# Flamingo block: a reordered beginning and reordered last weighings

## The chip, the cores and the metric

One Trainium2 chip, all 8 cores. The four batches of 256 tokens are cut into 8 pieces of 128 tokens, one for each core; every core projects keys and values of the whole context for itself, and the cores don't exchange anything. The metric is the device time of the slowest core in microseconds, as the median of 3 runs.

## The reference, cut to what matters

```python
x = x + tanh(g_xattn) * xattn(layernorm(x), ctx)      # ctx: 4 x 1601 = 6404 rows of 256
x = x + tanh(g_ffn)   * ffn(layernorm(x))

def xattn(x, cond):                 # 16 heads of 16
    q = (x @ Wq + bq) / 4
    k, v = split(cond @ Wkv + bkv)
    q, k = int8(q, per head and token), int8(k, per head and token)
    v = int8(v, per column over all rows)
    attn = uint8(softmax(q @ k.T), per row)
    return (attn @ v) @ Wp + bp

def ffn(h):                         # 64 experts of 64, top 8, and a shared expert
    return sum_e share[e] * down_e(silu(gate_e(h)) * up_e(h)) + sigmoid(h @ g) * shared(h)
```

int8 and uint8 stand for a division by a scale, a rounding and a multiplication back (`_fq_sym`, `_fq_unsigned`).

## The kernel before, in words

Instructions stand in a program of their own for each engine (`block.sync`, `gpsimd`, `scalar`, `tensor`, `vector`), which run in order and wait on semaphores. The order is written out by hand.

**Stage 1, keys and values.** The context comes in 13 chunks of 512 rows (the last one 260), already transposed by the host. ScalarE (ACT) casts each chunk to the high part (`split_high`, L541), VectorE (DVE) and GpSimd (POOL) each subtract it from one half for the low part (`split_low`, L1027 and L436). TensorE (PE) multiplies in three products per 128-deep slice (`product`, L82; `project_k`, L710; `project_v`, L748). The K bias is added by a matmul of `ones` with `bk3`, whose rows 0 to 2 hold the bias in three bf16 parts (`add_bias`, L727), while all other rows are 0. DVE finds the scale of each head and token and rounds to integers (`quantise`, L1071: `amax`, scale, `kinv`, `kint`, `kq`). POOL splits the scaled keys into bf16 parts (`split_keys`, L442), PE transposes them (`turn_keys`, L761), ACT takes them out of PSUM (`take_turned`, L554). SyncE (SP) puts three heads straight into the three slots of `kT` (`near`, L359) and stores the rest in DRAM, from where `load_head` (L368) brings it later. Rows of a slot that a head doesn't fill must be 0: `kT`, `qT` and `q0` are cleared at the start, all by POOL (L430 to L434, L456). Chunk 0 is treated apart, in `pk_first`: its first half is loaded ahead, and in `project_k(0)` PE makes tiles 0 and 2, adds both biases, then makes tiles 1 and 3.

PE's order by chunk (L777 to L806): K of chunk c, in places a small product for q, V of chunk c-1, the transposes of an earlier chunk's keys. `project_k(c)` waits for `k_taken` of chunk c-1, that is for DVE's `kint`. DVE's order (L1033 to L1126): low parts, the bias parts (L1040 to L1050), low part of chunk 1, `weights_low(1)`, `identb`, and then chunk by chunk `quantise`, `v_maxima` and the low part of a chunk two ahead. `normalise_x` (statistics of x, L1055) stands in chunk 0, `finish_h` in chunk 1. Between these two ACT takes a root (L575). On PE the transposes of `h` stand between K of chunk 2 and V of chunk 1 (L780).

**Stage 2, attention**, head by head: scores on PE (L840), copies with row maxima on DVE (L1141), exponentials to uint8 on ACT (L623), transposes of the packed bytes on PE (L868), unpacking to bf16 on POOL (L508), weighing of v on PE (`weigh`, L871). The last three heads, 13 to 15, are drained in an order of their own (L920 to L945): the unpackings are shared out, `unpack14` and L1172 on DVE, L512 and L515 on POOL, L660 on ACT. `weigh` goes through four groups of the context in the order of `ORDER14` and `ORDER15`. `stay_awake(n)` (L915) issues n matmuls of `ones` on `ones` whose result nobody reads.

**Stage 3**, projection, second layernorm, router, and 17 steps of expert groups, the weights split on ACT, DVE and POOL. It begins when DVE has normalised the sums (`on`, L1185).

## Time and profile before

| | us |
|---|---|
| median of 3 runs (lowest, highest) | 305.12 (303.86, 306.02) |
| the profiled execution | 304.21 |
| its span on the slowest core, 7 | 302.4 |
| spans of all cores | 300.2 to 302.4 |
| PE, DVE, ACT, POOL busy on core 7 | 266.4, 258.1, 210.5, 212.5 |

The profile follows one execution; the span runs from the first to the last instruction of a core. PE is TensorE's matmuls, PEld its weight loads. An entry such as [2.50 <-DVE kint L1085] behind an instruction says that its engine sat idle for 2.50 us before it, and what ended that. PEclk is the granted clock of TensorE as a share of 2.4 GHz. A matmul's duration reaches beyond the start of the next one, since matmuls are pipelined.

### The profile page before, as it was taken

How to read it: one execution, taken by the hardware profiler on the slowest of the kernel's cores; microseconds unless marked ns; L12 is line 12 of the kernel's file. 1: busy time of each engine (PE TensorE's matmuls, PEld its weight loads, DVE VectorE, ACT ScalarE, POOL GpSimd, SP SyncE). 2: the span in 40 equal slices, each digit the busy share in tenths (PEclk: the TensorE clock that was granted, in tenths of full speed). 3: DMA queues.
4: the chain of work that ended last, by engine and by line, in shares of the span. 5: the costliest groups of instructions: out<-in, count | busy, mean ns of one | idle time of the engine just before them, and what ended most of it. 6: DMA issues, size and time to landing. Idle time of an engine off the chain costs nothing.

```text
span 302.4 us, 6386 instructions; the slowest of 8 cores (300.2 to 302.4 us)
## 1 busy us (share of the span) xinstructions
PE 266.4 (88%) x2566; PEld 204.6 (68%) x2566; DVE 258.1 (85%) x425; ACT 210.5 (70%) x202; POOL 212.5 (70%) x163
## 2 busy tenths in 40 slices
PE   0496899999999998988788888888888998899996
PEld 0495788888888886654555555555555797688885
DVE  1869997999999889999999999999999986676641
ACT  3414334444544458899999999999999895866631
POOL 9629677677767668889988888888888965222220
PEclk9998899999999999999999999999999999999999
DMA  5999336333255423786688894454400029993000
GB/s 123 275 358 293 29 104 175 110 105 101 67 168 133 125 63 80 134 135 117 170 186 191 184 198 85 81 85 85 81 2 0 2 65 285 318 355 157 1 1 17
DMA packets 22404, 39.66 MB, mean 131 GB/s; under 512 B 4195, under 2 KB 16886, under 8 KB 21750
## 3 DMA queue, kind: packets, MB, share of 16 engines
q1 hardware_dynamic: 14342, 32.03, 43.8%
q10 hardware_dynamic: 8032, 7.23, 7.7%
q8 instruction: 20, 0.33, 0.5%
q14 instruction: 10, 0.08, 0.1%
HBM read 29.11 MB, written 8.32 MB: 124 GB/s over the span
## 4 chain that ended last, share of the span: by engine, by line
PE 44%; DVE 43%; ACT 6%; POOL 3%; DMA 2%; issue 2%; SPq 1%; DVEq 0%; POOLq 0%; ACTq 0%
DVE s L1141 31%; PE pt L770 5%; PE pacc L1003 5%; ACT e L623 4%; PE pk L85 3%; PE pk L86 3%; PE pk L87 3%; PE pv L85 3%; PE pv L86 3%; PE pv L87 3%; PE pgu L85 2%; PE pgu L87 2%; PE pgu L86 2%; POOL pT L508 2%; DMA vT<-in_ctx 2%
## 5 line engine op out<-in xcount | busy, mean ns | idle before, releaser
L1141 DVE TENSOR_SCALAR_CACHE_REDUCE s<-ps 128x1024 f32<-128x1024 f32 (+2 forms) x112 | 116.9, 1106 | 1.2 <-PE ps L840 1.1
L508 POOL TENSOR_SCALAR pT<-words 128x2048 bf16<-128x2048 uint8 (+1 forms) x56 | 87.3, 1577 | 7.9 <-ACT words L630 6.3
L623 ACT ACTIVATE e<-s,bias,sq 128x6404 uint8<-128x6404 f32 x15 | 86.0, 5730 | 1.1
L840 PE MATMUL ps<-kT,qT 128*128 128x512 bf16 (+2 forms) x208 | 61.9, 374 | 11.3 <-DVE s L1141 7.2
L551 ACT ACTIVATE vT<-pv,bv 128x512 f32<-128x512 f32 (+1 forms) x25 | 15.7, 677 | 43.4 <-PE pv L87 43.4
L449 POOL TENSOR_TENSOR kr<-kq 128x1024 f32<-128x1024 f32 (+1 forms) x13 | 24.3, 1873 | 26.0 <-DVE kq L1092 26.0
L85 PE MATMUL pk<-wkv_hi,ctx_hi 128*128 128x256 f32 x94 | 31.2, 331 | 3.4 <-DVE kint L1085 3.4
L840 PEld LDWEIGHTS ps<-kT,qT 128*128 128x128 bf16 x208 | 13.6, 97 | 28.9 <-DVE s L1141 25.8
L885 PEld LDWEIGHTS po<-v,pT 128*128 128x128 bf16 (+1 forms) x832 | 26.7, 96 | 9.2 <-POOL pT L508 6.1
L535 POOL TENSOR_TENSOR act_in<-gu,share 128x256 f32<-128x256 f32 (+1 forms) x17 | 10.1, 595 | 29.4 <-DVE gu L1225 29.3
L885 PE MATMUL po<-v,pT 128*128 128x16 bf16 (+1 forms) x832 | 28.3, 170 | 1.4 <-POOL pT L508 0.7
L452 POOL TENSOR_TENSOR klo<-kr 128x1024 bf16<-128x1024 f32 (+1 forms) x13 | 28.0, 2152 | 1.0
L868 PEld LDWEIGHTS pw<-ident,e 128*128 128x128 f32 x184 | 22.6, 141 | 8.5 <-issue 0.5
L868 PE MATMUL pw<-ident,e 128*128 128x128 f32 x184 | 27.7, 273 | 0.0
L86 PE MATMUL pk<-wkv_lo,ctx_hi 128*128 128x256 f32 x94 | 27.1, 289 | 0.0
L87 PE MATMUL pk<-wkv_hi,ctx_lo 128*128 128x256 f32 x94 | 26.8, 286 | 0.0
L1181 DVE TENSOR_TENSOR w_lo<-w,w_hi 128x1024 fp32r<-128x1024 f32 x14 | 17.4, 1247 | 9.0 <-ACT w_hi L674 9.0
L560 ACT COPY turned<-pt 128x1536 uint32<-128x1536 uint32 (+1 forms) x13 | 18.2, 1399 | 6.2 <-PE pt L770 4.7
L85 PEld LDWEIGHTS pk<-wkv_hi,ctx_hi 128*128 128x128 f32 x94 | 18.9, 201 | 3.9 <-issue 3.9
L85 PE MATMUL pv<-ctx_hi,wkv_hi 128*128 128x512 f32 (+1 forms) x50 | 20.7, 414 | 0.1
L86 PE MATMUL pv<-ctx_lo,wkv_hi 128*128 128x512 f32 (+1 forms) x50 | 19.6, 392 | 0.0
L87 PE MATMUL pv<-ctx_hi,wkv_lo 128*128 128x512 f32 (+1 forms) x50 | 19.5, 390 | 0.0
(201 smaller groups left out, 634.5 us busy)
## 6 DMA issues: line engine op xcount, KB each, us to landing
w<-in_experts SPq DMA_DIRECT2D x16, 768.0 KB, 10.5
kT<-kT_parts SPq DMA_DIRECT2D x13, 600.4 KB, 6.5
vT<-in_ctx SPq DMA_DIRECT2D x11, 512.0 KB, 11.1
kT_parts<-turned ACTq DMA_DIRECT2D x11, 384.0 KB, 5.0
kT_parts<-turned ACTq DMA_DIRECT2D x11, 240.0 KB, 3.9
kT<-turned SPq DMA_DIRECT2D x36, 48.0 KB, 3.8
wkv<-in_Wkv SPq DMA_DIRECT2D x2, 256.0 KB, 5.2
vT<-in_ctx SPq DMA_DIRECT2D x2, 256.0 KB, 5.1
```

The lines of the kernel that those rows point to most:

```text
L85: nc.tensor.matmul(out, a_hi, b_hi, start=start, stop=False)
L86: nc.tensor.matmul(out, a_hi, b_lo, start=False, stop=False)
L87: return nc.tensor.matmul(out, a_lo, b_hi, start=False, stop=stop)
L449: pool.tensor_tensor(flat(kr1[:, b])[:, 0:n], flat(kq[:, b])[:, 0:n], split_view(kq, b)[:, 0:n], ALU.subtract).then_inc(rest_ready, 1)
L452: pool.tensor_tensor(klo[b][:, :, :].rearrange("p i d -> p (i d)")[:, 0:n], flat(kr1[:, b])[:, 0:n], split_view(kr1, b)[:, 0:n], ALU.subtr ...
L508: nc.gpsimd.tensor_scalar(*unpacking(u % 2, g), 1.0, 0.0, ALU.mult, ALU.add).then_inc(unpacked, 1)
L560: nc.scalar.copy(turned[:, c % 2].bitcast(U32)[:, :, :, 0:w], pt[:, :, :, :].bitcast(U32)[:, :, :, 0:w]).then_inc(turned_taken, 1)
L623: nc.scalar.activation(e8[:, u % 2, :], s[:, u % 2, :], ACT.Exp, bias=bias[:, u % 2:u % 2 + 1], scale=sq[:, u:u + 1], accum_out=sums[:, u: ...
L840: mm = nc.tensor.matmul(ps[:, piece_buffer(u, c), b - a:b - a + m], qT[:, u, :], kT[:, u % NEAR, b:b + m], start=True, stop=True)
L868: mm = nc.tensor.transpose(out[0:m, (t % 4) * P:(t % 4 + 1) * P], ew[:, t * P:t * P + m], ident[:, :])
L885: mm = nc.tensor.matmul(po[:, u * HD:(u + 1) * HD], pT[0:m, u % 2, t, :], v[0:m, u, t, :], start=(t == 16 * order[0]), stop=(t == min(16 * ...
L1141: nc.vector.tensor_scalar(s[:, j, a:a + w], ps[:, piece_buffer(u, c), 0:w], 1.0, None, ALU.mult, ALU.max, accum_out=smax[:, j, c:c + 1]).t ...
```

## The change

At the beginning:

- PE issues 40 and 24 matmuls of `ones` around its first wait, and makes the tiles of chunk 0 in their order, each followed by its bias; it tells DVE when two of the four are done (`k_half`).
- The bias of K is loaded by ACT's queue, to 65 rows instead of 3. POOL makes the three bf16 parts, in rows 0, 32 and 64 of `bk3`, where DVE made them in rows 0 to 2.
- The three slots of `kT` are cleared by three engines: POOL slot 0, ACT slot 1 (an activation with scale 0), DVE slot 2.
- DVE quantises chunk 0 in two halves, with `weights_low(1)` and `identb` between them; `split_low(2)` follows at once, and `normalise_x` moves to chunk 1, behind its `quantise`.
- ACT takes a root of `ones` at the head. The root for x moves behind `take_v(0)`.
- On PE the transposes of `h` move behind V of chunk 1.

At the end of the attention `ORDER14` and `ORDER15` change, two turns of head 15 move between the weighings of head 14, and 39 filler matmuls become 18.

```diff
@@ -43,8 +44,8 @@
 FILL = [4, 4, 4, 2] + [0] * (H - 4)
-ORDER14 = [0, 1, 3, 2]
-ORDER15 = [1, 3, 0, 2]
+ORDER14 = [0, 1, 2, 3]
+ORDER15 = [1, 0, 3, 2]
 E = 64
...
@@ -358,7 +360,9 @@
                 if c == 0:
-                    sp.wait_ge(made, 6)
+                    sp.wait_ge(made, 3)
+                    sp.wait_ge(made_dve, 1)
+                    sp.wait_ge(made_act, 1)
                 sp.wait_ge(turned_taken, c + 1)
@@ -378,9 +382,8 @@
             sp.dma_start(raw(0, slice(0, D)), first[:, :, 0:D]).then_inc(first_in, 16)
-            sp.dma_start(bk, io["bkv"][:, 0:D].broadcast_to([PARTS, D])).then_inc(bk_in, 16)
             sp.dma_start(raw(0, slice(D, KC)), first[:, :, D:KC]).then_inc(ctx_in[0], 16)
-            sp.dma_start(ident[:, :], io["eye"]).then_inc(bk_in, 16)
+            sp.dma_start(ident[:, :], io["eye"]).then_inc(ident_in, 16)
             load(1)
...
@@ -429,8 +432,19 @@
             pool.memset(bk3[:, :].bitcast(U32), 0).then_inc(made, 1)
+            pool.memset(kT[:, 0, :].bitcast(U32), 0).then_inc(made, 1)
+            pool.wait_ge(bk_in, 16)
+            pool.wait_ge(made, 3)
+            hi, mid = (t.bitcast(BF16)[:, 1::2] for t in (bk, bkr))
+            lower, low = slice(32, BKROWS), slice(64, BKROWS)
+            pool.tensor_scalar(bk3[0:1, :], hi[0:1, :], 1.0, 0.0, ALU.mult, ALU.add).then_inc(bk3_ready, 1)
+            for at in (slice(32, 64), low):
+                pool.tensor_tensor(bkr[at, :], bk[at, :], hi[at, :], ALU.subtract).then_inc(bsteps, 1)
+            pool.wait_ge(bsteps, 2)
+            pool.tensor_scalar(bk3[32:33, :], mid[32:33, :], 1.0, 0.0, ALU.mult, ALU.add).then_inc(bk3_ready, 1)
+            pool.tensor_tensor(bk3[low, :], bkr[low, :], mid[low, :], ALU.subtract).then_inc(bk3_ready, 1)
+            pool.wait_ge(bk3_ready, PARTS)
             pool.memset(qT[:, :, :].rearrange("p a n -> p (a n)").bitcast(U32), 0).then_inc(made, 1)
-            pool.memset(kT[:, 0:2, :].rearrange("p a n -> p (a n)").bitcast(U32), 0).then_inc(made, 1)
             pool.memset(q0[:, :].bitcast(U32), 0).then_inc(made, 1)
@@ -453,7 +467,6 @@
             split_low(0)
-            pool.memset(kT[:, 2, :].bitcast(U32), 0).then_inc(made, 1)
             split_low(1)
@@ -560,6 +573,9 @@
+            act.dma_start(bk, io["bkv"][:, 0:D].broadcast_to([BKROWS, D])).then_inc(bk_in, 16)
+            act.wait_ge(made, 1)
+            nc.scalar.activation(ln2[:, 1:2], ones[:, 0:1], ACT.Sqrt)
             act.wait_ge(wk_in, 16)
@@ -568,17 +584,20 @@
             nc.scalar.copy(wkv_hi[:, :, D:2 * D], wkv[:, :, D:2 * D]).then_inc(w_hi, 1)
+            slot = kT[:, 1, :].bitcast(F32)
+            nc.scalar.activation(slot, ones[:, 0:1].broadcast_to(list(slot.shape)), ACT.Copy, scale=0.0).then_inc(made_act, 1)
             split_high(2)
             nc.scalar.copy(kq[:, 0], kint[:, :, :]).then_inc(k_first, 1)
-            act.wait_ge(qsteps, VAR1)
-            nc.scalar.activation(ln[:, 1:2], ln[:, 0:1], ACT.Sqrt).then_inc(root, 1)
             act.wait_ge(bv_in, 16)
                 take_v(c)
+                if c == 0:
+                    act.wait_ge(qsteps, VAR1)
+                    nc.scalar.activation(ln[:, 1:2], ln[:, 0:1], ACT.Sqrt).then_inc(root, 1)
                 if c == 1:
@@ -728,17 +747,16 @@
                 if c == 0:
-                    keys(0)
-                    pe.wait_ge(lo0_ready, 1)
-                    pe.wait_ge(lo1_ready, 1)
-                    keys(2)
-                    pe.wait_ge(bk3_ready, 1)
-                    pe.wait_ge(made, 2)
-                    add_bias(0)
-                    add_bias(2)
-                    for i in (1, 3):
+                    for i in range(tiles(0)):
+                        if i == 2:
+                            pe.wait_ge(lo0_ready, 1)
+                            pe.wait_ge(lo1_ready, 1)
                         keys(i)
+                        if i == 0:
+                            pe.wait_ge(bk3_ready, PARTS)
                         mm = add_bias(i)
+                        if i == 1:
+                            mm.then_inc(k_half, 1)
                 else:
@@ -771,18 +789,20 @@
+            def stay_awake(n, out=pgu[:, 3, 0:P]):
+                for _ in range(n):
+                    nc.tensor.matmul(out, ones[:, :], ones[:, :], start=True, stop=True)
+            pe.wait_ge(made, 1)
+            stay_awake(40, pq[:, 0:P])
             pe.wait_ge(w_lo, 1)
+            stay_awake(24, pq[:, 0:P])
             project_k(0)
                     project_k(c)
-                if c == 2:
-                    pe.wait_ge(bk_in, 32)
-                    pe.wait_ge(h_ready, 1)
-                    for k in range(KD):
-                        mm = nc.tensor.transpose(pq[:, k * P:(k + 1) * P], h[:, k * P:(k + 1) * P], ident[:, :])
-                    mm.then_inc(hT_turned, 1)
                 if c == 3:
@@ -795,6 +815,12 @@
                 project_v(c - 1)
+                if c == 2:
+                    pe.wait_ge(ident_in, 16)
+                    pe.wait_ge(h_ready, 1)
+                    for k in range(KD):
+                        mm = nc.tensor.transpose(pq[:, k * P:(k + 1) * P], h[:, k * P:(k + 1) * P], ident[:, :])
+                    mm.then_inc(hT_turned, 1)
                 if c == 7:
...
@@ -934,15 +956,17 @@
             weigh(H - 3, 2)
-            stay_awake(14, spare)
+            stay_awake(2, spare)
             weigh(H - 3, 3)
-            for g in (2, 3):
-                turn_packed(H - 1, g)
-            for u in (H - 2, H - 1):
-                for n in range(WG):
-                    weigh(u, n)
-                    if u == H - 2 or n == 0:
-                        stay_awake(5, spare)
+            weigh(H - 2, 0)
+            turn_packed(H - 1, 2)
+            weigh(H - 2, 1)
+            turn_packed(H - 1, 3)
+            weigh(H - 2, 2)
+            weigh(H - 2, 3)
+            stay_awake(16, spare)
+            for n in range(WG):
+                weigh(H - 1, n)
@@ -1030,6 +1054,7 @@
+            nc.vector.memset(kT[:, 2, :].bitcast(U32), 0).then_inc(made_dve, 1)
             weights_low(0)
@@ -1037,20 +1062,7 @@
-            dve.wait_ge(bk_in, 32)
-            hi, mid = (t.bitcast(BF16)[:, 1::2] for t in (bk, bkr))
-            unit = [ident[0:PARTS, n:n + 1] for n in range(PARTS)]
-            q.then(nc.vector.tensor_tensor(bkr, bk, hi, ALU.subtract))
-            q.then(nc.vector.tensor_tensor(bkl, bkr, mid, ALU.subtract))
-            dve.wait_ge(made, 2)
-            rows = bk3[0:PARTS, :]
-            q.then(nc.vector.tensor_scalar(rows, hi, unit[0], None, ALU.mult))
-            q.then(nc.vector.scalar_tensor_tensor(rows, mid, unit[1], rows, ALU.mult, ALU.add))
-            nc.vector.scalar_tensor_tensor(rows, bkl, unit[2], rows,
-                                           ALU.mult, ALU.add).then_inc(bk3_ready, 1)
             split_low(1)
-            weights_low(1)
-            nc.vector.tensor_copy(identb[:, :], ident[:, :]).then_inc(identb_ready, 1)
@@ -1071,21 +1083,18 @@
                 n, b = tiles(c), c % 2
-                scale = kscale if c else kscale_first
                 peak = amax_near if 5 <= c < NC - 1 and c != 7 else amax
                     dve.wait_ge(q_taken, 2)
-                ph = heads((pk if c else pk_first)[:, 0:n, :])
+                ph = heads(pk[:, 0:n, :])
                 dve.wait_ge(k_ready, c + 1)
                 kst.then(nc.vector.tensor_reduce(peak[:, 0:n * H], ph, AX.X, ALU.max, apply_absolute_value=True))
-                kst.then(nc.vector.tensor_scalar(scale[:, 0:n * H], peak[:, 0:n * H], 1.0 / 127.0, QMIN, ALU.mult, ALU.max))
-                kst.then(nc.vector.reciprocal(kinv[:, 0:n * H], scale[:, 0:n * H]))
+                kst.then(nc.vector.tensor_scalar(kscale[:, 0:n * H], peak[:, 0:n * H], 1.0 / 127.0, QMIN, ALU.mult, ALU.max))
+                kst.then(nc.vector.reciprocal(kinv[:, 0:n * H], kscale[:, 0:n * H]))
                 if c == 1:
                                         ALU.mult).then_inc(k_taken, 1)
-                if c == 0:
-                    return
                 dve.wait_ge(k_taken, c + 1)
@@ -1097,15 +1106,32 @@
+            def quantise_first(half):
+                tiles_at, at = slice(2 * half, 2 * half + 2), slice(2 * H * half, 2 * H * (half + 1))
+                ph = heads(pk_first[:, tiles_at, :])
+                kst.then(nc.vector.tensor_reduce(amax[:, at], ph, AX.X, ALU.max, apply_absolute_value=True))
+                kst.then(nc.vector.tensor_scalar(kscale_first[:, at], amax[:, at], 1.0 / 127.0, QMIN, ALU.mult, ALU.max))
+                kst.then(nc.vector.reciprocal(kinv[:, at], kscale_first[:, at]))
+                return nc.vector.tensor_tensor(heads(kint[:, tiles_at, :]), ph, last_axis(kinv[:, at], HD), ALU.mult)
+            dve.wait_ge(k_half, 1)
+            quantise_first(0).then_inc(ksteps, 1)
+            kst.n += 1
+            weights_low(1)
+            dve.wait_ge(ident_in, 16)
+            nc.vector.tensor_copy(identb[:, :], ident[:, :]).then_inc(identb_ready, 1)
+            dve.wait_ge(k_ready, 1)
+            quantise_first(1).then_inc(k_taken, 1)
+            split_low(2)
             for c in range(NC):
-                quantise(c)
+                if c >= 1:
+                    quantise(c)
                 qs = pq[:, D:2 * D]
-                if c == 0:
+                if c == 1:
                     normalise_x()
-                    split_low(2)
-                if c == 1:
                     finish_h()
```

## Rows read from the trace of the kernel before

**Rows 1.** Busy time by stretch, core 7: length, each engine's us (count), clock, DMA
```profile
18.00:37.30 19.30, 15.94 (x109) 13.69 (x108) 18.34 (x25) 6.93 (x10) 12.21 (x6) 0.91 0.79 214
37.30:119.80 82.50, 81.81 (x711) 71.63 (x712) 74.11 (x86) 41.15 (x49) 57.65 (x34) 1.00 0.40 112
119.80:237.80 118.00, 102.16 (x1165) 62.06 (x1162) 116.82 (x235) 115.65 (x69) 104.25 (x88) 1.00 0.57 112
237.80:249.90 12.10, 12.05 (x272) 11.82 (x273) 10.36 (x13) 11.18 (x12) 9.26 (x5) 1.00 0.20 47
```

**Rows 2.** Timeline of 9.5 to 23.5 us: start us, us, engine line op
```profile
9.82 2.76 POOL L456 MEMSET kT<- 128x3202 uint32 x1
...
10.63 2.09 DVE L1047 TENSOR_SCALAR bk<-turned,ident 3x256 bf16<-3x256 bf16 x1
...
14.68 0.61 PE L728 MATMUL pk_first<-bk,ones 128*128 128x256 bf16 x2 [3.04 <-DVE bk L1049]
...
18.33 1.23 DVE L1080 TENSOR_REDUCE amax<-pk_first 128x64 f32<-128x1024 f32 x1 [2.36 <-PE pk_first L728]
...
19.59 0.20 DVE L1081 TENSOR_SCALAR kscale_first<-amax 128x64 f32<-128x64 f32 x1
...
23.01 1.22 DVE L1080 TENSOR_REDUCE amax<-pk 128x64 f32<-128x1024 f32 x1
```

**Rows 3.** Busy time of DVE in four stretches of the start
```profile
14.62:18.33 3.71, 1.35 (x5) 1.00 0.99 340
18.33:21.55 3.22, 3.12 (x5) 1.00 1.05 375
21.55:22.40 0.85, 0.75 (x4) 1.00 1.00 340
26.79:37.15 10.36, 10.06 (x13) 0.84 0.59 105
```

**Rows 4.** Timeline: SP's issue of the bias, ACT's cast of chunk 1
```profile
2.12 0.57 SPq L381 DMA_DIRECT2D turned<-in_bkv  x1
...
11.04 1.04 ACT L546 CAST ctx_hi<-vT 128x1024 fp32r<-128x1024 f32 x1 [2.21 <-DMA vT<-in_ctx]
```

**Rows 5.** Groups by line and form, POOL: a step on 256 columns
```profile
L472 POOL TENSOR_TENSOR bp<-bp,x 128x256 f32<-128x256 f32 x1 | 0.7, 731 | 0.1
```

**Rows 6.** The tile vT (context loads) in 0 to 70 us
```profile
DMA to landing us min/median/max: 4.8/10.8/13.7
```

**Rows 7.** Timeline, a scale step of DVE beside POOL
```profile
22.79 2.11 POOL L463 TENSOR_TENSOR kq<-kq,kscale_first 128x1024 f32<-128x1024 f32 x1 [5.68 <-ACT kq L573]
...
24.26 0.68 DVE L1081 TENSOR_SCALAR kscale<-amax 128x64 f32<-128x64 f32 x1
```

**Rows 8.** Timeline of PE: K of chunk 2 and of chunk 3 start
```profile
26.94 0.36 PE L85 MATMUL pk<-wkv_hi,ctx_hi 128*128 128x256 f32 x1 [2.50 <-DVE kint L1085]
...
37.28 0.36 PE L85 MATMUL pk<-wkv_hi,ctx_hi 128*128 128x256 f32 x1 [0.86 <-DVE kint L1085]
```

**Rows 9.** Busy time in 28.4 to 31.8 us: core 0, then core 7
```profile
28.40:31.80 3.40, 2.58 (x19) 2.16 (x18) 3.36 (x4) 0.00 (x0) 3.40 (x3) 1.00 0.98 244
...
28.40:31.80 3.40, 3.40 (x18) 3.12 (x17) 3.29 (x5) 0.00 (x0) 3.40 (x3) 0.50 0.94 141
```

**Rows 10.** Timeline of the end of the attention
```profile
243.86 0.94 PE L918 MATMUL pw<-ones 128*128 128x128 bf16 x14
...
244.94 0.68 DVE L1157 CAST pT<-ps 65x512 bf16<-65x512 uint8 x1
...
245.22 2.35 ACT L660 CAST pT<-ps 128x2048 bf16<-128x2048 uint8 x2
...
245.71 2.29 DVE L1172 CAST pT<-pw 128x2048 bf16<-128x2048 uint8 x1
...
248.73 1.06 PE L885 MATMUL po<-v,pT 65*128 65x16 bf16 x36
...
249.90 0.42 DVE L1185 TENSOR_TENSOR on<-po,rsum 128x256 f32<-128x256 f32 x1 [1.54 <-PE po L885]
```

More of the change, by code:

```diff
@@ L34 @@
 PARTS = 3
+BKROWS = 32 * (PARTS - 1) + 1
 QR = PARTS * HD
@@ L63 @@
 QMIN = 1e-8
-VAR1, VAR2 = 7, 6
+VAR1, VAR2 = 3, 6
 def last_axis(ap, n):
@@ L203, in program @@
             pre[n] for n in ("turned", "h", "hT", "wq", "bq", "qf", "qint", "qturn", "qscale", "qinv"))
-        early = turned[0:PARTS, 1].rearrange("p a b n -> p (a b n)").bitcast(F32)
-        bk, bkr, bkl = (early[:, n * D:(n + 1) * D] for n in range(3))
+        early = turned[0:BKROWS, 1].rearrange("p a b n -> p (a b n)").bitcast(F32)
+        bk, bkr = (early[:, n * D:(n + 1) * D] for n in range(2))
         ctx_hi, ctx_lo, kq, kr1 = (pre[n] for n in ("ctx_hi", "ctx_lo", "kq", "kr1"))
@@ L237, in program @@
         first_in, hi_first, lo_first = sem("first_in"), sem("hi_first"), sem("lo_first")
-        made = sem("made")
+        made, made_dve, made_act, ident_in, k_half, bsteps = (
+            sem(n) for n in ("made", "made_dve", "made_act", "ident_in", "k_half", "bsteps"))
         identb_ready, bk3_ready = sem("identb_ready"), sem("bk3_ready")
@@ L404, in _ @@
                     sp.wait_ge(q_stored, 16 * PARTS)
-                    sp.wait_ge(made, 3)
+                    sp.wait_ge(made, 4)
                     sp.dma_start(qT[0:QR, :, :], qT_d.rearrange("g (h d) t n -> (d t) (g h) n", d=HD)).then_inc(q_loaded, 16)
@@ L914, in _ @@
                         weigh(u - LAG_PV, c - WG + 1)
-            def stay_awake(n, out=pgu[:, 3, 0:P]):
-                for _ in range(n):
-                    nc.tensor.matmul(out, ones[:, :], ones[:, :], start=True, stop=True)
             pe.wait_ge(copied, NSC * H)
```

## The prediction

> **What bounds the kernel now.** I read the stretches first [rows 1]. From 37.3 to 119.8 us TensorE (PE) is busy 81.81 of 82.50 us: the projection of keys and values runs at PE's pace. From 119.8 to 237.8 VectorE (DVE) is busy 116.82 of 118.00: the attention runs at the pace of its copies of the scores. From 237.8 to 249.9 PE again shows 12.05 of 12.10, but part of that is filler (products of ones). Before 37.3 the bound is DVE: 18.34 of 19.30 us, PE only 15.94. So whatever comes earlier at 37.28, where the first K product of chunk 3 starts on the word of DVE [rows 8], moves all that follows by the same amount, and so does whatever ends earlier at 249.90, where DVE takes the last sums.
>
> Then the timeline of the start on core 7 [rows 2]. DVE takes the bias apart; its TENSOR_SCALAR starts at 10.63 and lasts 2.09 us, until the POOL memset (9.82 + 2.76 = 12.58) is over. PE gets the bias rows at 14.68, after 3.04 idle us, makes two tiles at the low clock, and DVE starts to quantise chunk 0 at 18.33 and chunk 1 at 23.01.
>
> **The start, part by part.** PE is no longer late. Bias rows made on POOL: memsets of ones and bk3, one kT slot (2.76 as in [rows 2]) end near 3.9 us. Five steps on 256 columns follow, none dearer than the 0.73 of a TENSOR_TENSOR of that width [rows 5], so at most 3.65, two of them being one-input scalings; I take 3.4 with the hops; they want the bias DMA. It is issued on ACT's queue; at a landing of 4 to 6 us the rows stand at 7.4 to 9.4. The next two memsets (under 1.2 us) come out at 8.6 to 10.6, and the low part of chunk 0 behind them, wanted near 9, is late by at most 1.7 us. PE starts tile 0 when it does now, on DVE's word. Two tiles at the low clock took 18.33-14.68 = 3.65 us with their biases [rows 2], so all four end by 15.1 even cold, by about 12 warm. DVE wants the first half only after chunk 1's high part, which ACT starts at 11.04 on a DMA and ends at 12.08 [rows 4], and the second half near 16. The ones products and the tile order therefore earn cover, not time: their value I take as 0 (between 0 and 1, where tile 3 is late).
>
> The DVE memset of a slot (estimate 2.8 to 3.4 from the POOL one) and the ACT fill (under 3.25, from 1.04 for 1024 columns [rows 4]) stand before DVE's first wait is over and between ACT casts that nobody awaits before 17 us: 0. If DVE and POOL memset one after the other, the bias rows come 3 us later, at 10.4 to 12.4, still before DVE's want of 12.8: 0 again. The Sqrt at the head only moves a table load. Skipping SP's issue of the bias (0.57 [rows 4]) brings the next loads no earlier by more than that; I take 0, range -0.6 to +0.5 (65 rows of 1 KB now instead of 3).
>
> DVE from 12.1 us, then: lo(1), weights_low(1) and identb 1.35 (first row of [rows 3]); chunk 0 quantised in halves, 3.22 whole (the second), 3.9 in halves (one more scale step 0.20 [rows 2] and about half a reciprocal and fixed parts; range 3.2 to 4.2); lo(2) 23.01-22.40 = 0.61. Sum 5.9, end 18.0. Now the waits of DVE for POOL: the scale step took 0.20 with POOL idle [rows 2], 0.68 (24.26 to 24.94) beside a POOL TENSOR_TENSOR that ran from 22.79 to 24.90 [rows 7]. In the new order POOL's low parts of chunks 1 and 2 (about 12.8 to 14.1 and 16.5 to 17.8) lie beside the two scale steps: +0.6 and +0.8. Chunk 1's quantisation then starts at 19.4 instead of 23.01, 3.6 earlier (2.4 to 5.0 by these bounds).
>
> The Trainium skill's page "SBUF — State Buffer", section "Who interferes with whom", has it that the port pair which VectorE shares with GpSimd is held for a whole instruction and that the other engine blocks. By that rule the start is worth 1.4 us less than the bare sum; without it the sum would be 1.4 more. By that rule, both rows of the trace agree.
>
> From there to the end of chunk 1's kint took 3.78 (23.01 to 26.79, the end of the kint ahead of the PE row of [rows 8]); POOL's scaling of chunk 0 now starts right behind it, so I add 0.5 of blocking. The next stretch, to the end of chunk 2's kint, took 10.36 with DVE busy 10.06 (fourth row of [rows 3]). It gains the statistics of x, 0.85 (the third), which came before, and a bare wait for ACT's root, 0.25 (0 to 0.6); behind ACT's root wait stands the cast of chunk 3, wanted much later. Some 2.9 us of this stretch is DVE blocked by POOL; I let 0.4 go. The h transposes, moved behind the V product, no longer make PE wait. Sum at 37.28: -3.6 +0.5 +0.85 +0.25 -0.4 = **-2.4 us**, range -1.0 to -5.
>
> **The end.** Filler: before, 14 products of ones lasted from 243.86 to 244.6, ahead of the last weighing of head 13, and 25 more stood between the rest. Now 2, and 16 in one piece. DVE's cast of group 2 of head 15 ran from 245.71 to 248.00, right behind its cast of the tail of head 14, 244.94 to 245.62 [rows 10]. Ahead of the turn that releases it 0.7 of filler goes and a weighing (0.4) comes, so it is released some 0.3 earlier, but DVE is free only at 245.62 and the cast ends at 247.9. The last operands before that are ACT's two casts, from 245.22 over 2.35 to about 247.6 [rows 10] and bound by ACT's own exponentials. Head 14 is weighed by 246.2, the filler ends at 247.1, and of head 15 only group 2 (16 products, 0.4) is left when its cast ends; before, the 36 products of three groups started at 248.73 behind the last filler [rows 10]. End near 248.6 instead of 249.8: **-1.1 us** (0 to -1.3). The exponentials, POOL and DVE casts don't move, so there is nothing more. What follows `on` depends on it alone; the weights' loads are far ahead.
>
> Total -2.4 -1.1 = -3.5. The profiled execution took 304.21 (span 302.4 and 1.8 around it), 0.9 under the median 305.12: it would take 300.7, the median 301.6.
>
> **The rivals.** *The clock falls where PE is the bound.* On core 7 PE sat idle 2.50 us ahead of 26.94 [rows 8], and from 28.4 to 31.8 it had the low level, 1.2 GHz, shown as 0.50; core 0 kept 2.4 GHz, 1.00 [rows 9]. That fall was nearly free, as DVE was the bound. The new order has two larger gaps: about 4 us ahead of chunk 2 (PE has V of chunk 0 done near 20.3, waits to 24.2) and, with the h transposes moved, 2 to 3.7 in one piece ahead of chunk 3. A fall in the first is free again, and shortens the second; a fall in the second costs half of 3.4, 1.7: 303.3. For it: the sizes of the gaps. Against: the first fall fills the second gap.
>
> *DVE escapes POOL.* If most of the 2.9 + 1.4 us of blocking goes, the start is worth 5 instead of 2.4: 299.1. For it: POOL gets to its work earlier. Against: both work lists are as long as before.
>
> *The end gives nothing*, because another operand of head 15 is last: 302.7.
>
> *Slower: the bias is late on POOL, and its queue holds everything.* POOL is in order: behind the bias wait stand the low parts of chunks 0, 1 and 2, for which PE waits. With a landing at L, the rows stand at L+3.4, chunk 0's low part at L+5.5, its keys at L+7.2, wanted at 16.3: free to L = 9.1, then us for us. All 3.5 are eaten at 12.6; at 13.7, the latest time to landing of any context load [rows 6], it is 1.1 slower: 306.2. Against: the DMA is second or third in line, and the least time to landing in that row is 4.8.
>
> **How the numbers follow.** Forecast 301.6 (300.5 to 302.5): 0.43. Clock 303.3: 0.21. DVE escapes 299.1: 0.17. End gives nothing 302.7: 0.13. Bias late 306.2: 0.06 (from 305 up). A difference of 1% (302.07) is about what this kernel's measurement can tell from none. Faster than that: most of the forecast's 0.43, all of the escape's, a few hundredths of the others: 0.58. Within 1%: 0.37. Slower by more: 0.05. Range 299.2 to 304.0: about one in ten lies above, one in ten below.
>
> **What would show it.** DVE: no rows of bias before 12 us, amax of chunk 1 near 19.4, kint of chunk 2 done near 34.7. PE: K of chunk 3 near 34.9, and its granted clock there; a level of 0.50 after that start is the first rival. POOL: the bias steps over by 9.4. ACT: one table load before 20 us. End: `on` 3.5 earlier, its last 16 products right behind DVE's cast. Wrong would be a DVE idle for PE or POOL before 20 us, a scale step of 0.2 in every chunk, or a start of `on` set by ACT.

## The result and the profile after

The changed kernel takes 300.9 us in the median of four runs (299.75 to 301.25), the kernel before in the same series 305.11 (303.86 to 306.02): ratio 0.987, 95% interval 0.984 to 0.990. Forecast was 301.6, range 299.2 to 304.0. The profiled execution took 299.75 with a span of 298.0 on the slowest core, 5; before, 304.21 and 302.4. All times and ratios here are of fast executions: in single ones the cores of one die run at a lower granted clock and take 10 us and more longer, and those are left out.

The stretches of core 5, cut as [rows 1], at K of chunk 3, 82.5 us later, near the end of the attention and at `on`:

```profile
18.00:34.55 16.55, 13.01 (x78) 11.14 (x76) 15.55 (x22) 5.04 (x9) 12.07 (x6) 0.79 0.82 236
34.55:117.05 82.50, 81.80 (x711) 71.62 (x712) 74.43 (x86) 41.81 (x49) 57.66 (x35) 1.00 0.46 112
117.05:234.00 116.95, 101.70 (x1153) 61.70 (x1151) 115.79 (x232) 115.00 (x68) 103.54 (x86) 1.00 0.56 113
234.00:246.00 12.00, 11.36 (x267) 11.03 (x266) 11.30 (x16) 11.16 (x14) 9.96 (x6) 1.00 0.05 14
```

In the 82.5 us behind K of chunk 3, PE does the same 711 products in the same time, 81.80 us against 81.81: the projection was moved as a block, by 2.75 us, the difference of its starts. The bound of the start is still DVE (15.55 of 16.55).

The start in the timeline of core 5, against [rows 2, 4, 7, 8]:

```profile
1.48 2.73 DVE L1057 MEMSET kT<- 128x3202 uint32 x1 [1.48 <-PEq L1286]
...
5.08 0.40 POOL L440 TENSOR_SCALAR bk<-turned 1x256 bf16<-1x256 bf16 x1 [1.29 <-DMA turned<-in_bkv]
...
6.36 0.62 ACT L580 CAST wkv_hi<-wkv 128x512 fp32r<-128x512 f32 x1 [3.47 <-DMA wkv<-in_Wkv]
...
7.40 0.93 POOL L445 TENSOR_TENSOR bk<-turned 1x256 bf16<-1x256 f32 x1
...
12.05 0.69 DVE L1054 TENSOR_TENSOR ctx_lo<-vT,ctx_hi 128x512 fp32r<-128x512 f32 x1 [2.84 <-ACT ctx_hi L559]
12.10 1.77 POOL L453 TENSOR_TENSOR ctx_lo<-vT,ctx_hi 128x512 fp32r<-128x512 f32 x1 [1.86 <-ACT ctx_hi L559]
...
13.38 0.52 DVE L1114 TENSOR_SCALAR kscale_first<-amax 128x32 f32<-128x32 f32 x1
...
16.33 1.29 POOL L453 TENSOR_TENSOR ctx_lo<-vT,ctx_hi 128x512 fp32r<-128x512 f32 x1 [2.46 <-ACT ctx_hi L559]
16.39 1.27 DVE L1114 TENSOR_SCALAR kscale_first<-amax 128x32 f32<-128x32 f32 x1
...
19.28 1.22 DVE L1091 TENSOR_REDUCE amax<-pk 128x64 f32<-128x1024 f32 x1
19.93 1.93 POOL L476 TENSOR_TENSOR kq<-kq,kscale_first 128x1024 f32<-128x1024 f32 x1 [2.31 <-ACT kq L591]
20.54 1.37 DVE L1092 TENSOR_SCALAR kscale<-amax 128x64 f32<-128x64 f32 x1
...
23.90 0.55 PE L86 MATMUL pk<-wkv_hi,ctx_hi 128*128 128x256 f32 x1 [3.50 <-DVE kint L1096]
...
33.16 1.22 DVE L1096 TENSOR_TENSOR kint<-pk,kinv 128x1024 int8<-128x1024 f32 x1
```

The bias rows are ready at 8.33 (7.40 + 0.93), and from 12.05 to the last kint DVE waits for nobody, but for 0.34 us for ACT's root. Three of its scale steps last until the POOL instruction beside them is over: 0.52, 1.27 and 1.37 us where 0.20 stood with POOL idle [rows 2]. The third ends with POOL's scaling (19.93 + 1.93 = 21.86). The slowest core meets all three; on five of the eight cores the second step found POOL idle and took 0.18 to 0.19. Against the kernel before, DVE starts its low part of chunk 1 at 12.05 instead of 14.55, because the bias steps are gone from its list, and the 2.36 us of waiting for PE behind it [rows 2] are gone.

The end, against [rows 10]:

```profile
242.49 0.55 PE L911 MATMUL po<-v,pT 128*128 128x16 bf16 x16
...
242.78 2.27 DVE L1198 CAST pT<-pw 128x2048 bf16<-128x2048 uint8 x1
...
243.54 1.05 PE L795 MATMUL pw<-ones 128*128 128x128 bf16 x16
244.43 1.46 PE L911 MATMUL po<-v,pT 128*128 128x16 bf16 x52
...
246.00 0.43 DVE L1211 TENSOR_TENSOR on<-po,rsum 128x256 f32<-128x256 f32 x1 [0.60 <-PE po L911]
```

All 52 products of head 15 now run in one piece behind the filler.

One measure serves all that follows. K3 is the start of the first K product of chunk 3, after which PE sets the pace; E is the time from K3 to the start of `on`, where DVE takes the last sums.

| | K3 by core (mean) | E |
|---|---|---|
| before | 35.68 to 37.28 (36.64) | 212.60 to 212.63 on all cores |
| after | 31.97 to 34.53 (33.20) | 211.46 to 211.48 on seven cores, 213.01 on core 4 |

K3 carries everything that happens at the start, and spreads by 1.6 to 2.6 us over the cores: in the changed kernel DVE starts on chunk 1 at 10.5 to 12.1 us, as its load lands, and the chain behind it takes 6.2 to 7.2 us, as it meets POOL or not. From one execution to the next of kernels with the same start, the mean of K3 moved between 33.2 and 33.6. E hardly spreads, so a tenth of a microsecond can be read from it. On the slowest cores: K3 2.75 earlier, E shorter by 212.62 - 211.47 = 1.15, and what lies behind the start of `on` 52.5 before and 52.0 after. Together 4.4, the difference of the spans.

### The profile page after: what moved, and what is told of

Its sections match the earlier page's. It is cut to its first block, busy times and chain, and to the rows that moved or that the text cites. A ratio compares the mean times of both kernels' runs of the same rounds, so it can differ in the third digit from the quotient of the medians.

```text
span 298.0 us, 6476 instructions; the slowest of 8 cores (296.1 to 298.0 us)
## 1 busy us (share of the span) xinstructions
PE 269.1 (90%) x2609; PEld 207.5 (70%) x2609; DVE 258.0 (87%) x425; ACT 212.0 (71%) x203; POOL 209.2 (70%) x167
## 4 chain that ended last, share of the span: by engine, by line
PE 46%; DVE 39%; ACT 6%; POOL 3%; DMA 3%; issue 2%; SPq 1%; DVEq 0%; POOLq 0%; ACTq 0%
DVE s L1167 31%; PE pt L788 5%; PE pacc L1027 5%; PE pk L86 4%; PE pk L87 4%; PE pk L88 4%; ACT e L642 4%; PE pv L86 3%; PE pv L87 3%; PE pv L88 3%; DMA vT<-in_ctx 3%; PE pgu L86 2%; PE pgu L88 2%; PE pgu L87 2%; PE pk L747 2%; POOL pT L521 2%
## 5 line engine op out<-in xcount | busy, mean ns | idle before, releaser
L453 POOL TENSOR_TENSOR ctx_lo<-vT,ctx_hi 128x512 fp32r<-128x512 f32 (+2 forms) x13 | 16.5, 1271 | 4.6 <-ACT ctx_hi L559 4.6
```

## The experiments

Each run names its kernel's median and its ratio to the kernel before, timed on the same chip.

**The two halves by themselves.** The first run has the kernel before with the new order of the last weighings; the second the changed kernel with the old one.

```diff
-            stay_awake(14, spare)
+            stay_awake(2, spare)
             weigh(H - 3, 3)
...
+            weigh(H - 2, 0)
+            turn_packed(H - 1, 2)
+            weigh(H - 2, 1)
+            turn_packed(H - 1, 3)
...
```

The diff is that of the first run, without the two lines of `ORDER14` and `ORDER15`; the second takes the same lines of the changed kernel back.

> The kernel before with the new end of the attention alone. Theory: the end is worth 1.1 us and the start nothing here, so 304.0 where before has 305.1 (ratio 0.996), and the stretch from the start of K of chunk 3 to the start of `on` (before 212.6, changed kernel 211.5) is 211.5. Rival (the end gives nothing, all came from the start): 305.1 and 212.6.

> The changed kernel with the old end. Theory: the start is worth 2.8 to 3.1 us: 302.1 where before has 305.1 (ratio 0.990), K of chunk 3 starting near 34.5 on the slowest core, and 212.6 from there to `on`. Rival (the parts help each other or stand in each other's way): not the sum of the two, off by more than 0.5.

New end alone: 302.98 us, 0.995 (0.992 to 0.998); E 211.45 to 211.49 on seven cores, 211.97 on core 0, K3 35.9 to 38.4 (mean 36.9, before 36.6). New start alone: 301.81, 0.990 (0.988 to 0.993); E 212.6 on seven cores and 214.15 on core 7, where the clock fell behind K3, K3 32.7 to 34.8. Within their intervals the two add up, 0.5% and 1.0% for the 1.3% of the whole: each moves its own measure and leaves the other's.

**What of the end is filler.** The kernel before with 18 products of ones instead of 39, and neither order nor turns moved:

```diff
-            stay_awake(14, spare)
+            stay_awake(2, spare)
             weigh(H - 3, 3)
             for g in (2, 3):
                 turn_packed(H - 1, g)
-            for u in (H - 2, H - 1):
-                for n in range(WG):
-                    weigh(u, n)
-                    if u == H - 2 or n == 0:
-                        stay_awake(5, spare)
+            for n in range(WG):
+                weigh(H - 2, n)
+            stay_awake(16, spare)
+            for n in range(WG):
+                weigh(H - 1, n)
```

> The kernel before with the old orders and the old place of the turns at the end, but with 18 filler matmuls where it has 39. Theory A: the filler was the whole gain of the end, because the last operand comes from DVE's cast at the same time in either order: 211.5 to 211.7 from K of chunk 3 to `on`, total 304.0 to 304.2. Theory B: the order counts, head 14 is held by its group 3, and the reorder gives part: 211.9 or more. If TensorE's clock falls without the filler: over 213.

303.27 us, 0.995 (0.994 to 0.997); E 211.89 to 211.92 on all cores: the filler, 18 products in two pieces for 39 in six, is 0.71 of the 1.14. The other 0.43 is the new place of the turns and the new `ORDER14` and `ORDER15` together, which no run separates. The timeline of its core 6 (K3 at 37.70) shows where:

```profile
245.08 0.66 PE L868 MATMUL pw<-ident,e 128*128 128x128 f32 x4 [0.15 <-ACT e L655]
...
245.83 1.46 PE L885 MATMUL po<-v,pT 128*128 128x16 bf16 x52
245.95 2.28 DVE L1172 CAST pT<-pw 128x2048 bf16<-128x2048 uint8 x1
...
248.04 1.46 PE L885 MATMUL po<-v,pT 128*128 128x16 bf16 x52
```

DVE's cast starts 208.25 behind K3, as in the changed kernel (242.78 - 34.53 = 208.25). But PE waits for ACT ahead of the two turns, and has all 52 products of head 14 still to do; in the changed kernel 16 of them ran before the turns and 16 between. So head 15 starts at 210.34 behind K3 instead of 209.90. It is PE's own queue that ends last here, not the cast. In the changed kernel the 16 products of ones (from 243.54 to 244.43) still stand in that queue; no run took them out.

**Products of ones at the head.** Both calls taken out of the changed kernel.

```diff
-            stay_awake(40, pq[:, 0:P])
             pe.wait_ge(w_lo, 1)
-            stay_awake(24, pq[:, 0:P])
             project_k(0)
```

> The changed kernel without the 64 matmuls of ones ahead of the first key tile. Theory: they earn cover and no time: K of chunk 0 is done near 15 instead of 12.9 us, which DVE wants only at 15.7, so 0 to 0.3 us more than the changed kernel (301). Rival (a cold TensorE delays chunk 1's keys, and DVE waits for them): K of chunk 1 done after 19.3 us and 1 to 2 us more (302 to 303).

300.1 us, 0.984 (0.982 to 0.987); amax of chunk 1 at 17.6 to 19.1 and K3 at 32.4 to 34.4, as with them. They earn no time. E is 213.0 on cores 4 and 5, the first of them the slowest: the clock fell behind K3 there.

**Chunk 0 in one piece.** The halves, `k_half` and the second scale step go; `weights_low(1)` and `identb` stand ahead of the quantisation.

```diff
-            dve.wait_ge(k_half, 1)
-            quantise_first(0).then_inc(ksteps, 1)
-            kst.n += 1
             weights_low(1)
...
-            quantise_first(1).then_inc(k_taken, 1)
+            quantise_first().then_inc(k_taken, 1)
```

> The changed kernel with chunk 0 quantised whole, after weights_low(1) and identb. Theory: the halves cost DVE 0.6 us of fixed parts and put a second scale step beside POOL's low part of chunk 2, while the keys of chunk 0 are done at about 12.9, before DVE is through identb at 13.6: K of chunk 3 starts 0.8 to 1.5 earlier, 299.4 to 300.1. Rival (the halves earn what they were made for, DVE would wait for the second half of the tiles): K of chunk 3 later by 0.5 or more, 301.4 or more.

299.75 us, 0.984 (0.983 to 0.986), K3 32.3 to 34.1, mean 33.16 against 33.20. The gain of 0.8 to 1.5 expected at K3 did not come, and the interval overlaps that of the changed kernel. In the timeline of its core 0 the scale step is free, but the lock sits elsewhere:

```profile
12.09 1.67 DVE L1046 TENSOR_TENSOR wkv_lo<-wkv,wkv_hi 128x512 fp32r<-128x512 f32 x1
...
15.19 0.20 DVE L1112 TENSOR_SCALAR kscale_first<-amax 128x64 f32<-128x64 f32 x1
```

The subtraction, 0.68 elsewhere, waits out POOL's low part (to 13.21), and so it does on seven of the eight cores (1.65 to 1.76); on core 5 it starts later and takes 0.69. Halves or whole, DVE meets that instruction with something.

**The maxima in PSUM.** If POOL's hold is on what the scale step reads from SBUF, a step whose input lies in PSUM should run free. There was such a tile, `amax_near`; `quantise_first` gets it too.

```diff
-                peak = amax_near if 5 <= c < NC - 1 and c != 7 else amax
+                peak = (amax_near if c == 1 or 5 <= c < NC - 1 and c != 7 else amax)
```

> The changed kernel with the row maxima of chunks 0 and 1 written to PSUM, so that DVE's scale step has no SBUF input. Theory (DVE is held by POOL while POOL runs): the three scale steps, 0.52, 1.27 and 1.37 us on the slowest core of the changed kernel, all take about 0.2; K of chunk 3 starts 1 to 2.4 us earlier (31.2 to 32.5 on most cores instead of 32.7 to 34.5); 299 to 300 where the changed kernel has 300.9. Rival (the long steps are the step's own cost or only a waiting for something else): the steps stay long and 300.9.

300.82 us against 304.54 before, 0.989 (0.987 to 0.990): no faster than the changed kernel. The timeline of its core 5:

```profile
12.27 1.77 POOL L453 TENSOR_TENSOR ctx_lo<-vT,ctx_hi 128x512 fp32r<-128x512 f32 x1 [2.62 <-ACT ctx_hi L559]
13.56 0.19 DVE L1114 TENSOR_SCALAR kscale_first<-pq 128x32 f32<-128x32 f32 x1
...
16.24 0.19 DVE L1114 TENSOR_SCALAR kscale_first<-pq 128x32 f32<-128x32 f32 x1
...
17.46 1.46 DVE L1054 TENSOR_TENSOR ctx_lo<-vT,ctx_hi 128x512 fp32r<-128x512 f32 x1
...
18.71 2.02 POOL L476 TENSOR_TENSOR kq<-kq,kscale_first 128x1024 f32<-128x1024 f32 x1 [0.34 <-ACT kq L591]
20.10 0.22 DVE L1092 TENSOR_SCALAR kscale<-pq 128x64 f32<-128x64 f32 x1
...
22.20 1.57 DVE L1101 TENSOR_TENSOR kq<-kint,kscale 128x1024 f32<-128x1024 int8 x1
```

All three steps are free (0.19, 0.19, 0.22 for 0.52, 1.27, 1.37). The first and the third stand beside a running POOL instruction. The second, on this core, does not: POOL's low part of chunk 2 starts only at 17.08. On core 2 it does, and is as short:

```profile
14.76 1.28 POOL L453 TENSOR_TENSOR ctx_lo<-vT,ctx_hi 128x512 fp32r<-128x512 f32 x1 [2.44 <-ACT ctx_hi L559]
...
15.21 0.19 DVE L1114 TENSOR_SCALAR kscale_first<-pq 128x32 f32<-128x32 f32 x1
```

But DVE now meets POOL with other instructions. On core 5 the low part of chunk 2 costs 0.8 more (1.46 for 0.68), and kq of chunk 1, which took 1.22 in the changed kernel, takes 1.57 here and up to 2.27 on other cores (mean 1.88). K of chunk 2 starts 1.3 earlier on the mean (21.26 for 22.58), K3 only 0.6 (32.56 for 33.20): nearly all of the difference is kq's 0.66. Then E is 212.8 to 214.0 on seven cores and 211.47 on one. PE idles 3.1 to 3.8 us in one piece ahead of K3, where it was 0.0 to 1.2 on seven cores of the changed kernel, and its clock falls behind K3 and takes back what was won.

**Where a fall of the clock costs.** In the changed kernel PE on core 5 idles 3.50 ahead of K of chunk 2 and has the low level there; on core 4 it idles 2.18 there and 2.70 ahead of K3, and has the low level behind K3. The columns of the busy times as in [rows 1]:

```profile
core 4: us, PE busy (x) PEld busy (x) DVE busy (x) ACT busy (x) POOL busy (x), PEclk, DMA share, GB/s
...
24.00:28.00 4.00, 4.00 (x27) 3.36 (x26) 3.90 (x6) 0.62 (x2) 3.68 (x4) 1.00 1.03 340
...
32.00:36.00 4.00, 4.00 (x24) 3.77 (x25) 3.60 (x3) 0.00 (x0) 2.76 (x2) 0.69 0.71 181
...
core 5: us, PE busy (x) PEld busy (x) DVE busy (x) ACT busy (x) POOL busy (x), PEclk, DMA share, GB/s
...
24.00:28.00 4.00, 4.00 (x19) 3.81 (x20) 3.45 (x9) 1.14 (x2) 3.76 (x2) 0.50 1.01 329
...
32.00:36.00 4.00, 3.96 (x43) 3.54 (x42) 3.71 (x5) 3.03 (x5) 0.58 (x2) 1.00 0.14 26
```

The two runs that test it: 45 products of ones ahead of K of chunk 2, into the first gap (both runs); and 45 more ahead of the transposes before K3, into the second (the second run).

```diff
             for c in range(1, NC + 1):
+                if c == 2:
+                    stay_awake(45, pq[:, D:D + P])
                 if c < NC:
                     project_k(c)
...
+                if c == 2:
+                    stay_awake(45, pk_first[:, 0, 0:P])
```

> The changed kernel with 45 matmuls of ones (2.6 us warm) in TensorE's gap ahead of K of chunk 2. Theory: the clock no longer falls there, K of chunk 2 and V of chunk 1 are done 1.7 earlier, and the gap ahead of K of chunk 3 grows from 1.4 to over 3 us: the clock falls there instead, where TensorE is the bound. K of chunk 3 starts as now, but from there to `on` most cores take 212.5 to 213.1 instead of 211.47: 302.0 to 302.6. Rival (a fall never costs, or ones keep it up for good): 211.47 and 300.9 or less.

> As the one with ones ahead of K of chunk 2, and 45 more ahead of the key transposes of chunk 0, so that both gaps are filled. Theory: no fall in either place, 211.47 on every core, and a total set by the core whose K of chunk 3 starts last: 300.3 to 300.9, that is at most 0.5 better than the changed kernel. Rival (the filler gets in the way): K of chunk 3 starts later than DVE's word.

First gap filled: 301.54 us, 0.991 (0.989 to 0.993), 0.4 to 0.5 points above the changed kernel's two ratios, 0.987 and 0.986. E is 212.96 to 213.04 on six cores, 211.47 on two. Both filled: 299.97, 0.985 (0.983 to 0.987), clear of the first; E 211.47 to 211.68 on all eight, and K3 as DVE allows it (32.7 to 35.0). From the windows of core 4, first gap filled, then both:

```profile
34.00:38.00 4.00, 4.00 (x22) 3.75 (x21) 2.48 (x3) 0.00 (x0) 3.90 (x2) 0.57 0.84 210
```

```profile
34.00:38.00 4.00, 4.00 (x42) 3.67 (x41) 3.96 (x4) 0.03 (x1) 3.92 (x2) 1.00 0.71 202
```

22 products against 42 in the same four microseconds. A fall of the clock behind K3 costs 213.01 - 211.47 = 1.54 us, one at K of chunk 2 nothing: in the changed kernel the stretch from K of chunk 2 to K3 takes 10.63 us on core 5 with the low level in it (34.53 - 23.90) and 10.63 on core 4 without. DVE is the bound there, and the slow products fill the second gap.

**Both of the last two together.** Maxima in PSUM, 25 products of ones ahead of K of chunk 2, 45 ahead of the transposes.

> The changed kernel with the maxima of chunks 0 and 1 in PSUM, and with 25 matmuls of ones ahead of K of chunk 2 and 45 ahead of the key transposes of chunk 0. Theory (PSUM maxima alone made K of chunk 3 0.65 us earlier on the mean of the cores, 32.56 against 33.2, and the clock's fall behind it took 1.5 back): with no fall 211.47 on all cores, the last K of chunk 3 near 33.3, total 298.5 to 299.2. Rival (the fall and the earlier DVE are not what set the total): 300 or more.

300.93 us (298.59 to 301.91), 0.987 (0.984 to 0.990), where 298.5 to 299.2 was expected. The fillers did their part, E is 211.47 to 211.88. But K3 has a mean of 33.0, hardly before the 33.20 of the changed kernel: kq of chunk 1 now takes 1.65 to 2.54 us (mean 2.16, for 1.22). Seven cores of the profiled run have spans of 295.2 to 297.7, core 0 299.2. There the weights came late (cast at 6.44 us) and the 24 products of ones stood in front of the first K product. They took 2.74 us where core 5 of the changed kernel had 1.51, and the bias product behind them 0.44 for 0.28, so TensorE ran at the low level (the record of the granted clock begins only at 13.5 us on this core). DVE waited 1.66 us for chunk 0:

```profile
6.44 0.62 ACT L580 CAST wkv_hi<-wkv 128x512 fp32r<-128x512 f32 x1 [3.54 <-DMA wkv<-in_Wkv]
...
8.06 2.74 PE L795 MATMUL pq<-ones 128*128 128x128 bf16 x24 [2.62 <-DVE wkv_lo L1052]
...
11.99 0.44 PE L747 MATMUL pk_first<-bk,ones 128*128 128x256 bf16 x1
...
13.83 0.70 DVE L1117 TENSOR_REDUCE pq<-pk_first 128x32 f32<-128x512 f32 x1 [1.66 <-PE pk_first L747]
```

The time is that of the slowest core. On this one the landing of the weights decides, and what was taken from DVE's work gains little.

**The clears and the bias load.** Three kernels on one chip: the changed kernel once more; all three slots cleared by POOL ahead of the bias rows; and the 65-row bias load on SP's queue, behind the first half chunk, where the 3-row load had been.

```diff
-            pool.memset(kT[:, 0, :].bitcast(U32), 0).then_inc(made, 1)
+            pool.memset(kT[:, :, :].rearrange("p a n -> p (a n)").bitcast(U32), 0).then_inc(made, 1)
```

(here ACT's activation and DVE's memset go as well), and

```diff
+            sp.dma_start(bk, io["bkv"][:, 0:D].broadcast_to([BKROWS, D])).then_inc(bk_in, 16)
...
-            act.dma_start(bk, io["bkv"][:, 0:D].broadcast_to([BKROWS, D])).then_inc(bk_in, 16)
```

> The changed kernel once more, on the chip of the three others: 300.9, ratio 0.987; from K of chunk 3 to `on` 211.47 where the clock holds and 213.0 where it falls.

> The changed kernel with all three slots of kT cleared by POOL at the head. Theory: POOL's queue holds the bias rows to 12.6 us and the low part of chunk 0 to 14.5, K of chunk 1 is done at 19.8, after DVE wants it (18.1 mean), so amax of chunk 1 starts 1.5 to 2 us later than in the changed kernel and the total is 302 to 303: sharing out the clears earned that much as cover. Rival (the clears are hidden anyway): amax of chunk 1 as in the changed kernel (17.2 to 19.3) and 300.9.

> The changed kernel with the bias load (still 65 rows) on SP's queue behind the first half chunk. Theory: ACT's cast of the weights, at 4.3 to 6.4 us now and at 3.9 to 4.3 in the kernel before, is back at about 4, because the 65 rows no longer stand between the first loads; the total is unchanged (within 0.5 of 300.9), as DVE waits for chunk 1 either way. Rival (the weights' lateness is paid): 1 to 2 us faster.

| | median us | ratio to before | K3 (mean) | E |
|---|---|---|---|---|
| changed | 300.25 | 0.986 (0.983 to 0.989) | 32.4 to 34.3 (33.5) | 211.5 on 8 cores |
| clears on POOL | 304.85 | 1.000 (0.998 to 1.003) | 35.4 to 38.0 (36.2) | 212.8 to 213.0 on 6, 214.2, 211.5 |
| bias on SP | 302.15 | 0.993 (0.990 to 0.996) | 33.3 to 36.3 (34.8) | 211.5 on 7, 213.0 on 1 |

With 8.11 us of clears ahead of the bias rows the whole change is worth nothing: K3 is 2.8 later on the mean, and the clock falls behind it on top (E + 1.5). No run has POOL clear the slots behind the bias rows, so it is this order that is priced, and not the sharing out as such. The timeline of core 5 of that kernel:

```profile
1.02 8.11 POOL L433 MEMSET kT<- 128x9606 uint32 x1
...
11.62 1.15 POOL L443 TENSOR_TENSOR bk<-turned 1x256 bf16<-1x256 f32 x1
...
12.83 0.28 PE L743 MATMUL pk_first<-bk,ones 128*128 128x256 bf16 x1 [1.50 <-POOL bk L443]
...
13.98 0.69 DVE L1108 TENSOR_REDUCE amax<-pk_first 128x32 f32<-128x512 f32 x1 [1.68 <-PE pk_first L743]
...
14.82 0.55 PE L86 MATMUL pk_first<-wkv_hi,ctx_hi 128*128 128x256 f32 x1 [0.88 <-POOL ctx_lo L451]
...
22.92 1.23 DVE L1086 TENSOR_REDUCE amax<-pk 128x64 f32<-128x1024 f32 x1 [2.06 <-PE pk L743]
```

and its windows:

```profile
16.00:20.00 4.00, 4.00 (x21) 3.72 (x20) 3.44 (x8) 0.00 (x0) 1.14 (x1) 0.50 0.94 291
```

The bias rows stand at 12.77. PE idles 1.50 for them and 0.88 for POOL's low part of chunk 0, has the low level from there to about 20.9, and now it is PE that DVE waits for, 1.68 and 2.06 us: chunk 1's quantisation starts at 22.92, about where it was before the change [rows 2].

The bias on SP's queue was expected to be neutral and cost 1.9 us by the medians. The weights come back to 4.0 to 4.7 us, as expected. But POOL's first bias step, which waits for the landing, starts at 5.6 to 7.4, against 4.0 to 5.1 in the changed kernel, and ACT starts on chunk 1 at 11.0 on the mean instead of 10.2. Core 4, the one with the latest K3:

```profile
7.44 0.40 POOL L441 TENSOR_SCALAR bk<-turned 1x256 bf16<-1x256 bf16 x1 [3.65 <-DMA turned<-in_bkv]
...
16.54 0.69 DVE L1113 TENSOR_REDUCE amax<-pk_first 128x32 f32<-128x512 f32 x1 [0.44 <-PE pk_first L747]
...
20.84 1.23 DVE L1091 TENSOR_REDUCE amax<-pk 128x64 f32<-128x1024 f32 x1 [1.68 <-PE pk L747]
```

The bias comes 2.4 us later than on core 5 of the changed kernel, PE idles 2.99 for its rows, and DVE waits 2.1 for PE, whose windows show the low level (0.50) from 12 to 16 us. "Trainium Kernel Development and Optimization" of the Trainium skill, section "Key Constraints", holds that loads from several queues interleave on the same 16 DMA engines, so that a second queue only saves issue time. The row of the issue gave 0.57 us for that [rows 4], and 1.9 were measured. The traces share it out in part: K3 is 1.3 later on the mean, and 0.84 of that stands already where DVE starts on chunk 1 (12.11 for 11.27). Only core 4 waits for PE by more than a microsecond, and on core 6, the slowest, the clock fell behind K3 (E 213.0). Why chunk 1 comes later by more than the issue stays open, and the old load of 3 rows in that place was not run.

## Why the prediction came out, step by step

- **DVE's chain from 12.1 us: right.** Chunk 1's quantisation was to start at 19.4; it does at 19.28. The two locks on chunk 0's scale steps were priced at 0.6 and 0.8; above the 0.18 of a free one they measured 0.34 and 1.09, in sum 1.43 for 1.4. That holds for the slowest core; the second lock stands on three cores of eight, so meeting it is in part chance.
- **From there to K3: right in sum.** The lock on chunk 1's scale step is 1.37 for 0.68 [rows 7], +0.69 (forecast 0.5). The next stretch takes 34.38 - 23.75 = 10.63 instead of 10.36, +0.27 where +0.85 for the statistics, +0.25 for the root and -0.4 made +0.7. The root took 0.34; the -0.4 was the term that was too small, as a step of 128x1 that took 1.16 beside POOL before takes 0.16 now. K3 comes at 34.53 (forecast 34.9), 2.75 earlier (forecast 2.4).
- **The end: right.** 1.15 for 1.1, and the filler in one piece ends 209.9 behind K3, where the forecast had 247.1 - 37.28 = 209.8. What it had wrong is who ends last: it had the last 16 products follow DVE's cast, but the cast is over at 245.05 and PE works through its 52 without a gap until 245.9. It is PE's order that counts.
- **The sum is short by 0.9 us** (span 4.4, forecast 3.5): 0.35 at K3, 0.05 at E, and 0.5 behind `on`, where the changed kernel has 52.0 on every core and the one before 51.9 to 52.6. No step foresaw the last. It sits in one place: before, PE took the transposes of the second `h` 0.61 us after DVE had written it on core 7 (0.06 to 0.73 over the cores), and it takes them 0.05 to 0.06 after it on all cores of every other run, also with the old start, the old end, or both with less filler. So neither half of the change explains it; whether it belongs to the kernel before or to its one profiled execution is open.
- **Clears: the price of 0 was right for what they cost, wrong as the price of the edit.** DVE's memset (2.73) delays nobody. ACT's fill (2.87) holds the cast of chunk 2 back to 15.22, where it starts at 13.70 with the clears on POOL, and so puts POOL's low part of that chunk beside the second scale step; whether DVE would then have met it elsewhere was not tested. But sharing them out is what gets the bias rows ready early, and with all of them on POOL ahead of those rows 4.6 us are lost. The forecast had the pieces: it said that the rows of the bias are free up to a landing at 9.1 us. With all clears on POOL the bias steps start at 9.30, and almost everything is gone; with a landing at 7.44 and rows at 10.6 DVE already waits 2.1, where rows at 10.4 to 12.4 were still priced at 0. The break-even was placed at least 1.7 us too late. It compared the rows with DVE's want of chunk 0 and counted PE at full clock; what was late is also chunk 1's K product (2.06 and 1.68 of waiting), made by a PE that had idled for the rows and had the low level. The rival "bias late on POOL", given 0.06, has the true mechanism and too mild a price.
- **The bias load's queue: mis-sized.** Priced at 0 (-0.6 to +0.5); with the 65 rows on SP's queue it measured 1.9. It also moved the weights, which no step had: their cast starts at 4.3 to 6.4 us instead of 3.9 to 4.3. On the cores of the changed kernel DVE's want at 12 us covers that; the combined kernel shows the core where it doesn't.
- **Clock rival: mechanism right, and luck that it did not count.** It said that a fall in the first gap is free and protects the second. So it was on seven cores; on core 4 it fell behind K3 and cost 1.54 (forecast 1.7). That core had the earliest K3, 31.97, and so did not set the time. It can count: in the profiled runs of the new start alone, without ones, with chunk 0 whole and with the bias on SP, one or two cores of eight have the fall behind K3, and one of them is each time the slowest; the changed kernel run again has none.
- **"DVE escapes POOL", 299.1: did not happen.** With the scale steps freed the blocking moved to kq, K3 came only 0.6 earlier, and the clock gave it back.
- **Ones products: 0, as forecast. Halves: 0.** The latter was counted as costing 0.7 of DVE's time; the kernel without them doesn't show it, since POOL's low part then holds another instruction.

So the gain is 2.75 at the start on the slowest core, 1.15 at the end, and 0.5 that stays open. Of the 3.73 by which chunk 1's quantisation starts earlier, 2.50 stand where DVE begins on chunk 1 (12.05 for 14.55), without the bias steps; the other 1.23 is the wait for PE that is gone, less what the locks and the halves cost. That split is read from the timelines: no run gives the bias steps back to DVE. No variant beat the changed kernel by more than the intervals allow.

## What to carry to other kernels

Price an edit by undoing it as well: a step that costs nothing in the new kernel can be what keeps the bound where it is, and here the place of the clears was worth 4.6 us and that of the bias load 1.9. A fall of TensorE's clock has a place: it is free while another engine is the bound, and filling that gap can move it to where it costs. Where two engines lock each other out, freeing one instruction can hand the wait to the next. Where the metric is the slowest of eight cores, look at the landing times of each core before removing a microsecond of work from the typical one.

## What the runs showed that was not expected

- POOL's hold on DVE goes by operands. Beside a running POOL instruction on core 5, a scaling of 128x32 or 128x64 took 0.52 to 1.37 us from SBUF and 0.19 to 0.22 from PSUM; DVE's memset of 3202 columns took 2.73 while POOL's of the same size, under way at the same time, took 2.77, so neither waited for the other, while DVE's TENSOR_SCALAR beside such a memset had waited to its end [rows 2]. The Trainium skill's "SBUF — State Buffer", section "Who interferes with whom", says that a DVE instruction contends when it goes through the pair shared with GpSimd, and stays clear with at most one SBUF input outside the two-port modes. By that, the PSUM rows agree, and so do the subtractions of two SBUF inputs that waited for POOL's reads (1.67 and 1.46 for 0.68). The hold goes both ways: POOL's low part of chunk 1, started just behind DVE's at 12.05, took 1.77 us, and that of chunk 2 1.29.
- The rows of an operand cost POOL nothing: its subtraction of 256 columns f32 took 0.60 us on 1 row and on 32 (the first two behind 5.08 us on core 5).
- ACT fills 3202 columns by an activation with scale 0 in 2.87 us, hardly slower than POOL's memset (2.77).
